# One 80-column product for value sums, beta and query sums of groups B and C, spread over the heads' channels by DMA

**Profile.** One profiled execution on the slowest core, in us unless ns is written; L12 is line 12 of the kernel. 1 busy time (PEld: TensorE's weight loads), 2 busy tenths in 40 slices (PEclk: granted clock), 3 DMA queues, 4 the chain that ended last, 5 costly groups with the idle time before them and its releaser, 6 DMA issues.

```text
span 83.0 us, 1825 instructions; the slowest of 8 cores (81.7 to 83.0 us)
## 1 busy us (share of the span) xinstructions
PE 77.3 (93%) x584; PEld 71.9 (87%) x584; DVE 54.6 (66%) x263; ACT 40.1 (48%) x93; POOL 27.1 (33%) x47
## 2 busy tenths in 40 slices
PE   4996999989998999899999999999999999999960
PEld 4995989747985898799999999999999999999950
DVE  0155798896099547999536165889695777657580
ACT  4303474796886999587897979910200000000000
POOL 5030122839986599990483004000000000000000
PEclk9999999999999999999999999999999999999999
DMA  0978997000000000000000000000020000200003
GB/s 14 155 139 227 381 375 292 16 0 0 0 0 0 0 12 0 0 4 0 0 0 0 0 12 0 0 0 0 0 71 0 0 0 0 95 0 12 0 1 94
DMA packets 2026, 3.94 MB, mean 47 GB/s; under 512 B 352, under 2 KB 1504, under 8 KB 1760
## 3 DMA queue, kind: packets, MB, share of 16 engines
q1 hardware_dynamic: 1872, 3.81, 15.8%
q10 hardware_dynamic: 144, 0.01, 0.1%
HBM read 3.29 MB, written 0.52 MB: 46 GB/s over the span
## 4 chain that ended last, share of the span: by engine, by line
PE 67%; DVE 11%; ACT 8%; DMA 7%; issue 3%; SPq 1%; DVEq 0%
PE down_ps L1263 32%; DMA attn_in<-in_attn 7%; PE up_ps L1250 7%; PE up_ps L1247 7%; PE up_ps L1248 6%; PE up_ps L1243 2%; PE ps L1096 2%; PE up_ps L1100 2%; DVE x_tm L844 2%; PE ps L1230 2%; DVE h_lo L715 2%; DVE x_tm L707 2%; ACT n_tm L482 2%; DVE bn_all L636 1%; ACT hidden_cm L541 1%
## 5 line engine op out<-in xcount | busy, mean ns | idle before, releaser
L1263 PEld LDWEIGHTS down_ps<-w_gated,hidden_cm 128*128 128x128 f32 x248 | 28.4, 192 | 0.3
L1263 PE MATMUL down_ps<-w_gated,hidden_cm 128*128 128x128 f32 x248 | 28.5, 275 | 0.0
L541 ACT ACTIVATE hidden_cm<-up_ps 128x384 f32<-128x384 f32 (+1 forms) x48 | 20.4, 455 | 8.7 <-PE up_ps L1250 7.2
L844 DVE SCALAR_TENSOR_TENSOR x_tm<-down_ps,comb_tm,x_tm 128x128 f32<-128x128 f32 x62 | 18.2, 345 | 6.9 <-PE down_ps L1263 6.8
L1247 PE MATMUL up_ps<-h_hi,w_hi 128*128 128x384 f32 (+1 forms) x40 | 14.6, 365 | 0.0
L1250 PE MATMUL up_ps<-h_lo,w_hi 128*128 128x384 f32 (+1 forms) x40 | 13.1, 328 | 0.3 <-DVE h_lo L715 0.3
L1248 PE MATMUL up_ps<-h_hi,w_lo 128*128 128x384 f32 (+1 forms) x40 | 13.0, 325 | 0.0
L383 POOL TENSOR_TENSOR r<-mv,minus_half 128x3 f32<-128x3 f32 (+1 forms) x6 | 4.8, 805 | 11.3 <-DVE mv L645 11.3
L1106 PE MATMUL down_ps<-warm 128*128 128x128 bf16 x80 | 7.2, 260 | 1.0 <-DVE warm L928 1.0
L1250 PEld LDWEIGHTS up_ps<-h_lo,w_hi 128*128 128x128 f32 x40 | 7.5, 188 | 0.6 <-DVE h_lo L715 0.6
L1247 PEld LDWEIGHTS up_ps<-h_hi,w_hi 128*128 128x128 f32 x40 | 7.5, 188 | 0.6 <-ACT hidden_cm L541 0.2
(11 more groups left out here) (138 smaller groups left out, 101.5 us busy)
## 6 DMA issues: line engine op xcount, KB each, us to landing
w<-in_w1T SPq DMA_DIRECT2D x1, 1024.0 KB, 9.0
w<-in_w2T SPq DMA_DIRECT2D x1, 1024.0 KB, 12.0
x_tm<-in_x SPq DMA_DIRECT2D x2, 192.0 KB, 6.4
attn_in<-in_attn SPq DMA_DIRECT2D x1, 264.0 KB, 5.9
wmod_sb<-in_wmod SPq DMA_DIRECT2D x1, 256.0 KB, 6.5
out<-x_tm SPq DMA_DIRECT2D x1, 192.0 KB, 1.9
out<-x_tm SPq DMA_DIRECT2D x3, 64.0 KB, 1.7
x_tm<-in_x SPq DMA_DIRECT2D x1, 128.0 KB, 3.1
```

The costliest lines, as they stand in the source:

```text
L541: nc.scalar.activation(hidden_of(g, e)[:, f], src, ACT.Gelu).then_inc(gelu_done, 1)
L844: ins = nc.vector.scalar_tensor_tensor(out=x2_tm[:, at], in0=down_bank(g, e, t), scalar=comb_tm[:, g.first_tile + t, e:e + 1], in1=x2_tm[: ...
L1263: ins = nc.tensor.matmul(down_bank(g, e, t), hidden_of(g, e)[:, f, tile(t)], w2_gated[:, e, f, :], start=f == 0, stop=f == 1)
```

**Old kernel.**

| what | before |
|---|---|
| time, median of 3 (range) | 84.67 us (84.64 to 84.77) |
| profiled execution | 84.8 us, span 83.0 us on its slowest core |
| spans of the cores | 81.7 to 83.0 us |
| granted TensorE clock | 1.0 on every core |
| busy | PE 77.3, PE weight load 71.9, DVE 54.6, ACT 40.1, POOL 27.1 us |
| DMA | 3.94 MB in 2026 packets |

**Task.**

```python
mod = silu(c) @ wmod                     # shifts sa, sb; scales ca, cb; gates ga, gb (floored at 0.25)
h = layernorm(x) * (1 + ca) + sa
q, k, v = h @ Wq, h @ Wk, h @ Wv         # 16 heads of 8 channels
beta = sigmoid(h @ Wbeta + b_beta)       # one per head
vsum = v.sum(over a head's 8 channels)   # one per head
# per head and token: state = state * beta + k * vsum; o = sum(q) * state
y = h + o @ Wo + b_o
x = x + ga * (ln_g * layernorm(y) + ln_b)
h = layernorm(x) * (1 + cb) + sb
# router: softmax of layernorm(h) @ gate, the best 2 of 8 experts, comb = their weights
x = x + gb * sum_e comb_e * (gelu(h @ w1_e) @ w2_e)
```

**Change tried.** Group A stays as it was. For B and C the three products with repeated weights become one with `narrow_w`, which has 16 columns each for value sums, query sums and beta, at partitions 0, 32 and 64 (80 columns, zeros between them). ACT reads the 48 useful partitions in the same three operations, and three DMAs per group copy each head's row to the 8 partitions of that head (`spread_heads`). The load of `w2` is issued after B's copies. The keys of B and C take `ps0`, the narrow product `ps1`. The orders of all five engines are written anew, and the numbers of dummy products too (28 before the first expert product, where there were 11, and 8 ahead of the transposes before them). New semaphores and buffers are left out here, and so are the parts of the orders after the first expert products of B.

```diff
@@ -80,17 +80,8 @@
 
             return up_ps[:, 0] if g is A else ps0
 
-        def beta_bank(g):
-            return up_ps[:, 1] if g is A else ps1
-
-        def v_bank(g):
-            return up_ps[:, 2] if g is A else ps0
-
         def k_bank(g):
-            return down_ps[:, 1] if g is A else ps1
-
-        def q_bank(g):
-            return up_ps[:, 0] if g is A else ps0
+            return down_ps[:, 1] if g is A else ps0
 
         def z_bank(g):
             return up_ps[:, 1] if g is A else ps1
@@ -114,7 +105,13 @@
 
         BETA, V, Q = range(3)
         made_w = sb("made_w", [P, 3, P])
-        head_sums = sb("head_sums", [P, 2, HEADS])
+        ROWS = 32
+        of_heads = {"v": slice(0, HEADS), "q": slice(ROWS, ROWS + HEADS), "beta": slice(2 * ROWS, 2 * ROWS + HEADS)}
+        VQ, NARROW = slice(0, ROWS + HEADS), slice(0, 2 * ROWS + HEADS)
+        narrow_w = sb("narrow_w", [P, 2 * ROWS + HEADS])
+        first_of_head = sb("first_of_head", [P, 2 * ROWS + HEADS])
+        minus_b_beta = sb("minus_b_beta", [P, 1])
+        narrow_bias = sb("narrow_bias", [P, 1])
         OF_K, OF_V, OF_Q = range(3)
         minus_bias_part = sb("minus_bias_part", [P, 3])
         half_b_beta = sb("half_b_beta", [P, 1])
@@ -334,7 +343,20 @@
             sp.dma_start(wmod_sb[:, rest], wmod[:, rest]).then_inc(wmod_b_loaded, 16)
             sp.dma_start(x_tm[:, C.tok], x[:, C.tok]).then_inc(x_loaded[C.k], 16)
             sp.dma_start(w1[:], w1T).then_inc(w1_loaded, 16)
+
+            def spread_heads(g, which, ready, dst):
+                sp.wait_ge(ready, g.k)
+                src = narrow_cm[of_heads[which], g.tok].rearrange("h (o n) -> h o n", o=1)
+                sp.dma_start(dst[:, g.tok], src.broadcast_to([HEADS, HEAD, g.n])).then_inc(spread[which], 16)
+
+            def spread_all(g):
+                spread_heads(g, "v", vq_done, vsum_cm)
+                spread_heads(g, "beta", beta_done, beta_cm)
+                spread_heads(g, "q", vq_done, q_cm)
+
+            spread_all(B)
             sp.dma_start(w2[:], w2T).then_inc(w2_loaded, 16)
+            spread_all(C)
 
             def store(g):
                 sp.wait_ge(added, nth(g, E, E))
@@ -367,6 +389,12 @@
                            allow_small_or_imprecise_dtypes=True).then_inc(consts, 1)
             nc.gpsimd.memset(mean_w[:], 1.0 / P).then_inc(consts, 1)
             nc.gpsimd.memset(routed[:, :, MEAN:], 1.0 / P).then_inc(consts, 1)
+            nc.gpsimd.memset(narrow_w[:], 0.0).then_inc(narrow_zero, 1)
+            nc.gpsimd.memset(first_of_head[:], 0.0).then_inc(narrow_zero, 1)
+            pool.wait_ge(narrow_zero, 2)
+            nc.gpsimd.affine_select(out=first_of_head[:, of_heads["beta"]], in_=first_of_head[:, of_heads["beta"]],
+                                    compare_op=ALU.not_equal, fill=1.0, base=0, pattern=[[-HEAD, HEADS]],
+                                    channel_multiplier=1).then_inc(first_set, 1)
             pool.wait_ge(consts, 5)
 
             def rstd(ln, g):
...
@@ -490,22 +518,39 @@
                 nc.scalar.activation(h_cm[:, g.tok], n1_bank(g)[:, 0:g.n], ACT.Identity, scale=scales[:, 0:1],
                                      bias=shift_a[:]).then_inc(h_done, 1)
 
-            def vsum(g):
-                act.wait_ge(v_ps_done, nth(g))
+            def vsum_a():
+                act.wait_ge(v_ps_done, 1)
                 act.wait_ge(bias_part_done, 2)
-                nc.scalar.activation(vsum_cm[:, g.tok], v_bank(g)[:, 0:g.n], ACT.Identity,
+                nc.scalar.activation(vsum_cm[:, A.tok], up_ps[:, 2, 0:A.n], ACT.Identity,
                                      bias=minus_bias_part[:, OF_V:OF_V + 1]).then_inc(vsum_done, 1)
 
-            def beta_root(g):
-                act.wait_ge(beta_ps_done, nth(g))
+            def beta_root_a():
+                act.wait_ge(beta_ps_done, 1)
                 act.wait_ge(bias_part_done, 1)
-                nc.scalar.activation(beta_tanh[:, g.tok], beta_bank(g)[:, 0:g.n], ACT.Tanh, scale=0.5,
+                nc.scalar.activation(beta_tanh[:, A.tok], up_ps[:, 1, 0:A.n], ACT.Tanh, scale=0.5,
                                      bias=half_beta_shift[:]).then_inc(beta_tanh_done, 1)
 
-            def beta(g):
+            def beta_a():
+                act.wait_ge(beta_tanh_done, 1)
+                nc.scalar.activation(beta_cm[:, A.tok], beta_tanh[:, A.tok], ACT.Identity, scale=0.5, bias=half[:])\
+                    .then_inc(beta_a_done, 1)
+
+            def narrow_vq(g):
+                act.wait_ge(narrow_ps_done, g.k)
+                act.wait_ge(narrow_bias_done, 1)
+                nc.scalar.activation(narrow_cm[VQ, g.tok], ps1[VQ, 0:g.n], ACT.Identity, bias=narrow_bias[VQ])\
+                    .then_inc(vq_done, 1)
+
+            def narrow_beta_root(g):
+                act.wait_ge(narrow_ps_done, g.k)
+                act.wait_ge(narrow_bias_done, 1)
+                nc.scalar.activation(beta_tanh[of_heads["beta"], g.tok], ps1[of_heads["beta"], 0:g.n], ACT.Tanh,
+                                     scale=0.5, bias=narrow_bias[of_heads["beta"]]).then_inc(beta_tanh_done, 1)
+
+            def narrow_beta(g):
                 act.wait_ge(beta_tanh_done, nth(g))
-                nc.scalar.activation(beta_cm[:, g.tok], beta_tanh[:, g.tok], ACT.Identity, scale=0.5, bias=half[:])\
-                    .then_inc(beta_done, 1)
+                nc.scalar.activation(narrow_cm[of_heads["beta"], g.tok], beta_tanh[of_heads["beta"], g.tok],
+                                     ACT.Identity, scale=0.5, bias=half[of_heads["beta"]]).then_inc(beta_done, 1)
 
             def modulate_h2(g):
 
...
@@ -543,47 +588,47 @@
 
             repeat_beta()
             modulate_h(A)
-            beta_root(A)
-            vsum(A)
-            beta(A)
+            beta_root_a()
+            vsum_a()
+            beta_a()
             normalize("1", B)
             modulate_h(B)
             copy_rows()
-            beta_root(B)
-            vsum(B)
-            beta(B)
-            normalize("1", C)
+            narrow_vq(B)
+            narrow_beta_root(B)
+            narrow_beta(B)
             round_w1(0)
+            round_w1(1)
             modulate_h2(A)
-            round_w1(1)
+            round_h2(A)
+            center_h2(A)
             gelu(A, 0, 0)
-            center_h2(A)
             gelu(A, 0, 1)
-            round_h2(A)
             gelu(A, 1, 0)
             gelu(A, 1, 1)
+            normalize("1", C)
             gelu(A, 2, 0)
-            modulate_h(C)
-            round_w1(2)
...
@@ -665,14 +710,20 @@
             def key_value(g):
 
                 dve.wait_ge(k_ps_done, nth(g))
-                dve.wait_ge(vsum_done, nth(g))
+                if g is A:
+                    dve.wait_ge(vsum_done, 1)
+                else:
+                    dve.wait_ge(spread["v"], 16 * g.k)
                 dve.wait_ge(bias_part_done, 2)
                 nc.vector.scalar_tensor_tensor(out=kv_cm[:, g.tok], in0=k_bank(g)[:, 0:g.n],
                                                scalar=minus_bias_part[:, OF_K:OF_K + 1], in1=vsum_cm[:, g.tok],
                                                op0=ALU.add, op1=ALU.mult).then_inc(kv_done, 1)
 
             def scan(g):
-                dve.wait_ge(beta_done, nth(g))
+                if g is A:
+                    dve.wait_ge(beta_a_done, 1)
+                else:
+                    dve.wait_ge(spread["beta"], 16 * g.k)
                 dve.wait_ge(kv_done, nth(g))
                 if g.k:
                     dve.wait_ge(scan_done, g.k)
@@ -682,11 +733,16 @@
 
             def read_state(g):
                 dve.wait_ge(scan_done, nth(g))
-                dve.wait_ge(q_ps_done, nth(g))
-                dve.wait_ge(bias_part_done, 3)
-                nc.vector.scalar_tensor_tensor(out=o_cm[:, g.tok], in0=q_bank(g)[:, 0:g.n],
-                                               scalar=minus_bias_part[:, OF_Q:OF_Q + 1], in1=state_cm[:, g.tok],
-                                               op0=ALU.add, op1=ALU.mult).then_inc(o_done, 1)
+                if g is A:
+                    dve.wait_ge(q_ps_done, 1)
+                    dve.wait_ge(bias_part_done, 3)
+                    ins = nc.vector.scalar_tensor_tensor(out=o_cm[:, g.tok], in0=up_ps[:, 0, 0:g.n],
+                                                         scalar=minus_bias_part[:, OF_Q:OF_Q + 1], in1=state_cm[:, g.tok],
+                                                         op0=ALU.add, op1=ALU.mult)
+                else:
+                    dve.wait_ge(spread["q"], 16 * g.k)
+                    ins = nc.vector.tensor_tensor(o_cm[:, g.tok], q_cm[:, g.tok], state_cm[:, g.tok], ALU.mult)
+                ins.then_inc(o_done, 1)
 
             def center_z(g):
 
@@ -866,12 +922,30 @@
 
             def sum_heads(n):
                 dve.wait_ge(attn_loaded, 16)
-                nc.vector.tensor_reduce(head_sums[:, n, :], by_head((wv, wq)[n]), AX_X, ALU.add)\
```

(276 more changed lines are left out.)

58 lines of the change are left out of this document (18 added, 40 removed).

**Outcome.** Change in run time: +10.7%.

| | before | after |
|---|---|---|
| time, median (range) | 84.72 us (84.64 to 84.87) | 93.53 us (93.46 to 93.70) |
| ratio, 95% interval | 1 | 1.107 (1.103 to 1.112) |
| spans of the cores in the profiled execution | 81.7 to 83.0 us | 91.0 to 91.7 us |
| mean granted TensorE clock | 1.0 on every core | 0.845 to 0.863 |

What follows compares the result with a forecast made beforehand. It took small steps across engines as the bound up to 19.68 us and TensorE alone from 33.77 to 78.78 us; 0.4 - 2.0 = -1.6 us, with 0.2 us left for stops, gave 83.3 us, range 82.4 to 84.5 us.

Steps and rivals of the forecast that it cites:

- The clock stays where it is: Whole kernel: not stated in the prediction, which took its durations from profile rows of the kernel before; no size given.
- A late w2 costs nothing: Load of `w2` moved behind group B's copies: the prediction named no cost for it; no size given.
- TensorE's saved products: TensorE: B's 1.4 us bring nothing; three down steps (0.89 us each) move ahead, z(C) back: 2.0 us less behind B's first expert product.
- B's `h_lo` comes 0.4 us later: Low part of group B's second norm, ahead of B's first expert product: ready near 34.2 us, 0.4 us later than before.
- 0.2 us for new stops: Allowance of 0.2 us for new stops, set against the summed gain of 1.6 us.
- The forecast's rival: Three copies take twice 1.9 us, B's and C's scans hold back DVE, B's `h_lo` 3 us later: 85.3 us; slower 0.14.

**Why the prediction was wrong.**

The main cause is TensorE's clock. In the changed kernel it falls from full to 0.81 at about 24 us and stays there to the end, and TensorE is what the kernel waits for in most of that time. In one execution of the changed kernel with `w2` loaded early and 1 MB loaded again late, the two cores that kept the full clock had spans of 83.4 and 84.1 us and the six others 89.8 to 90.4: the clock is worth about 6.4 us. The load that the change moved behind group B's copies sets it off. With that load put back alone the kernel took 86.3 us and 1 of 16 pairs of neighbouring cores fell, against 22 of 24 in the changed kernel; with the same 1 MB then loaded once more behind the copies, where no engine waits for it, 16 of 20 fell and it took 92.2 us. The same traffic added to the kernel before left it at 84.72 us with none of 40 pairs fallen, so the other half of the cause lies in the changed kernel itself, in its orders of the engines or in the narrow products and dummies in them. Which of these it is, stays open; 28 dummies aren't needed, as with 11 the clock fell too (15 of 24 pairs).

The 8.6 us between the median spans of the cores (82.65 and 91.25 us) come apart like this, by medians of the spans of single executions. The parts below the clock are argued from such differences, and they add up to 8.55 us:

| part | from which spans | us |
|---|---|---|
| the clock | 90.15 against 83.75, in one execution with the extra load | 6.4 |
| group B's norm and the experts behind the late `w2` | 91.25 of the changed kernel against 90.15 with `w2` early, both with the clock down | 1.1 |
| the rest of the change, at full clock | 83.7 with `w2` loaded first against 82.65 of before | 1.05 |

Point by point:

- **The clock stays where it is.** The prediction took every duration from rows at full clock and didn't say so. This is the step that failed, and the costliest: the clock went to 0.81, and eight down products took 1.07 us where 0.89 was counted. The rows of the kernel before couldn't have given the fall. They did show two things that the change took away: all large loads were done before the expert products began, and DVE stood idle for 2 us beside those products.
- **A late w2 costs nothing.** The prediction didn't price the moved load at all. GpSimd stood still for 2.10 us with the first gated weights ahead of group B's variance in its order, and the low part of B's second norm (`h_lo`), which B's first expert product needs, was ready at 36.79 us in place of 35.52 with `w2` loaded first. The spans put this at 1.1 us.
- **TensorE's saved products.** Two full-width products a group were to go, 1.4 us for C. They are gone, and the narrow product that is left took 0.84 us with its pipelined end, about as the keys' wide one beside it (0.81). The three down steps of group A were to move ahead of B's first expert product, and they did: with `w2` loaded first four of them run between 27.1 and 35.0 us.
- **B's `h_lo` comes 0.4 us later.** It was mis-sized even at full clock: 1.8 us, with `w2` loaded first. Group B's attention output (z) was 2.3 us late, near the 2 us forecast. But the forecast leaves about 9.5 us from there to `h_lo`, and it took 10.5: ACT had C's narrow beta, 0.61 us, ahead of B's normalization, which could otherwise have begun 0.5 us earlier, and `nmr`, three elements a partition, took 0.68 us on DVE beside a GpSimd product instead of 0.16.
- **0.2 us for new stops.** From B's `h_lo` to the last product the sum wanted 43.0 us, 2.0 less than before. With `w2` loaded first there are 44.2 us, from 35.5 to 79.7. TensorE waited 0.7 of these for C's attention at 39 us; the other 0.5 us are not traced. Together with the 1.4 us by which `h_lo` was missed this turns -1.6 into +1.0, and 85.72 to 85.88 us was measured for that kernel at full clock, 1.0 to 1.2 us over the 84.7 beside it. So without any effect of clock the change would still be slower.
- **The forecast's rival.** It was that the three copies take twice 1.9 us and the scans hold back all that follows. They did take 3.6 to 4.5 us, and B's scan started at 20.9 us instead of 18.4, 2.6 us later where 1 us was forecast. Yet this was not what the time hung on. B's scan waited only 0.2 us for its copy, behind value products that DVE itself reached late, and with `w2` loaded first DVE had B's attention rows ready at 23.3 us, while TensorE came to project them only at 24.1. Without C's copies, and with `w2` first, the kernel got no faster, because C's scan stands behind B's `h_lo` on DVE. The rival's price of 85.3 us doesn't come out of its own terms either: `h_lo` 3.0 us later, 2.0 us less behind it and 0.2 us for stops give 85.9.

**What to carry to other kernels.**

On a chip with all cores at work, look where large loads lie against the stretch in which every engine is full, and at the granted clock of each core, before any row is costed: here a load that no engine waits for took a kernel from 86.3 to 92.2 us. Don't move a load without asking which in-order engine has its first user ahead of something urgent; here a wait of 2.1 us on GpSimd for `w2` held up a variance that had nothing to do with it. A product saved on the full engine gives time only if what it waits for keeps its place, and here small delays took it back: one ACT operation of the next group (0.61 us) ahead of the current group's normalization, a DVE operation 0.5 us longer beside GpSimd, and a stop of 0.7 us on TensorE.

**What the runs showed of the hardware.**

- The granted clock fell to 0.81 by neighbouring pairs of cores, in 60 of 172 pairs over the changed kernel and all the variants, and never on one core of a pair alone. In every profile with a fallen pair it didn't come back to 1.0 before the end.
- Kernels with the changed order lost the clock on a few pairs even without a late load (4 of 32), the kernel before on none of 108. Of the kernel before with three copies and the load of `w2` behind them, which stopped TensorE for 6.4 us, 3 of 16 fell, by their mean clocks near 40 us (an estimate), so the changed order isn't needed for every fall.
- Full engines and a large load at once don't always bring it: in the changed kernel with `w2` early and 1 MB loaded again, a core with all four engines at 0.89 or more beside 442 GB/s at 24 to 25 us kept 1.00.
- A copy of 16 rows to 128 partitions inside SBUF moves 95 to 108 GB/s at a DMA share of 0.9, where the load of `w2` moves 352 to 418 GB/s at 0.85 to 1.0. 192 KB took 3.6 to 4.5 us to land, with or without another load beside it.
- With both operands in SBUF, DVE was slowed beside GpSimd. The timelines of the changed kernel (first two rows) and of the kernel with `w2` first (the other two):

```profile
20.92 1.02 DVE L731 TENSOR_TENSOR_SCAN state_cm<-beta_cm,state_cm,kv_cm 128x384 f32<-128x384 f32 x1 [0.21 <-DMA beta_cm<-narrow_cm]
21.98 0.91 DVE L744 TENSOR_TENSOR o_cm<-q_cm,state_cm 128x384 f32<-128x384 f32 x1
```

```profile
36.77 1.56 DVE L731 TENSOR_TENSOR_SCAN state_cm<-beta_cm,state_cm,kv_cm 128x384 f32<-128x384 f32 x1
...
38.38 0.54 DVE L744 TENSOR_TENSOR o_cm<-q_cm,state_cm 128x384 f32<-128x384 f32 x1
```

The same product took 0.91 us while GpSimd ran and 0.54 us once it had stopped (its last row ends at 37.51 us). The scan took 1.56 us where GpSimd's products beside it kept their 0.72 us, and 1.02 us where GpSimd's product beside it took 1.40 us, so now the one and now the other was slowed. The Trainium skill (SBUF — State Buffer, section "SBUF: two separate sides") says that DVE and GpSimd share one pair of ports under an exclusive lock, so that one blocks the other for a whole instruction; the 0.37 us that the product gained agree with it.
